# Weight loads on GpSimd, a deeper second-norm prefetch and new stage orders in a fused decoder-layer kernel

**Profile.** One profiled execution on the slowest core, in us unless ns is written; L12 is line 12 of the kernel. 1 busy time (PEld: TensorE's weight loads), 2 busy tenths in 40 slices (PEclk: granted clock), 3 DMA queues, 4 the chain that ended last, 5 costly groups with the idle time before them and its releaser, 6 DMA issues.

```text
span 985.8 us, 16660 instructions
## 1 busy us (share of the span) xinstructions
PE 745.4 (76%) x4848; PEld 440.4 (45%) x4865; DVE 471.0 (48%) x848; ACT 396.8 (40%) x570; POOL 272.0 (28%) x380
## 2 busy tenths in 40 slices
PE   0047489999997675526638989999999999997193
PEld 0024245555553333313324555666666666664051
DVE  4767768778666553434334675322222222221155
ACT  4656556667664433324323534333322233221020
POOL 1443647566653100000000000111111111106623
PEclk9978879999999897767769999999999999998587
DMA  9123323433347875353545334322222222228642
GB/s 363 64 83 107 118 75 97 129 97 93 101 130 227 218 216 186 110 197 100 169 137 167 128 117 151 110 78 79 80 85 85 85 75 77 83 76 288 202 140 85
DMA packets 68134, 128.32 MB, mean 130 GB/s; under 512 B 26416, under 2 KB 26416, under 8 KB 67440
## 3 DMA queue, kind: packets, MB, share of 16 engines
q1 hardware_dynamic: 58560, 96.45, 29.7%
q0 software_dynamic: 9520, 31.20, 10.4%
HBM read 83.06 MB, written 39.58 MB: 124 GB/s over the span
## 4 chain that ended last, share of the span: by engine, by line
PE 52%; DVE 12%; issue 11%; DMA 8%; POOL 5%; another core or an unknown queue 5%; ACT 4%; SPq 1%; POOLq 1%; DVEq 0%; ACTq 0%
PE banks L1458 38%; PE banks L1443 4%; PE banks L1423 3%; PE banks L1450 3%; DMA rows<-hC_d 3%; PE banks L1550 2%; DVE w_lo L1197 2%; DMA w_lo<-yB_d 2%; ACT w_hi L847 1%; POOL w_hi L697 1%; DMA hT<-hB_d 1%; DMA w_hi<-in_x,invT 1%; DVE w_lo L1141 1%; DVE w_hi L1149 1%
## 5 line engine op out<-in xcount | busy, mean ns | idle before, releaser
L1458 PE MATMUL banks<-w_hi,hT 128*128 (+1 forms) x1288 | 320.7, 326 | 10.9 <-issue 3.8
L1458 PE MATMUL banks<-w_lo,hT 128*128 (+1 forms) x644 | 209.9, 326 | 0.0
L1458 PEld LDWEIGHTS banks<-w_hi,hT 128*128 128x128 f16 x1288 | 127.9, 99 | 89.9 <-issue 17.8
L1458 PE MATMUL banks<-w_hi,cpT 128*128 (+1 forms) x426 | 145.9, 397 | 7.0 <-issue 5.6
L900 ACT ACTIVATE cs<-banks 128x352 f32<-128x352 f32 x71 | 32.9, 463 | 203.4 <-PE banks L1458 178.1
L1288 DVE TENSOR_TENSOR cpT<-banks,cpT 128x384 f16<-128x384 f32 x71 | 39.6, 557 | 149.8 <-ACT cpT L905 129.7
L1284 DVE TENSOR_TENSOR cs<-banks,cs 128x352 f32<-128x352 f32 x71 | 37.2, 524 | 151.4 <-ACT cs L900 142.0
L1450 PE MATMUL banks<-eyeH,rows 128*128 128x128 f16 x440 | 36.7, 226 | 81.9 <-DMA rows<-hC_d 67.9
L1423 PE MATMUL banks<-w_hi,w_lo 128*128 128x352 bf16 x384 | 81.4, 325 | 20.2 <-DVE w_lo L1265 10.8
L1458 PE MATMUL banks<-w_lo,cpT 128*128 (+1 forms) x213 | 84.7, 398 | 2.4 <-issue 2.3
L718 POOL COPY idx<-invC 128x1 int32 (+1 forms) x39 | 7.2, 184 | 285.8 <-PE banks L1450 285.8
(11 more groups left out here) (218 smaller groups left out, 1207.0 us busy)
## 6 DMA issues: line engine op xcount, KB each, us to landing
wstage<-in_wmoe SPq DMA_DIRECT2D x40, 544.0 KB, 3.6
yC_d<-yrow SPq DMA_DIRECT2D x39, 256.0 KB, 2.0
w_hi<-x_d SPq DMA_DIRECT2D x20, 256.0 KB, 5.6
yB_d<-yrow SPq DMA_DIRECT2D x19, 256.0 KB, 2.7
hB_d<-rows SPq DMA_DIRECT2D x17, 256.0 KB, 2.2
w_hi<-in_wgate SPq DMA_DIRECT2D x3, 1408.0 KB, 9.7
wstage<-in_ctxt SPq DMA_DIRECT2D x8, 512.0 KB, 3.6
x_d<-w_lo SPq DMA_DIRECT2D x16, 256.0 KB
```

The source lines that it names most:

```text
L1458: mm = pe.matmul(to, a(k, pa), w(k, pw), start=(begins and k == 0 and n == 0), stop=(ends and k == steps - 1 and n == 2))
```

**Starting point.**

- time before: 997.42 us median of 3 runs (984.42 to 999.14)
- time of the profiled execution: 987.48 us
- span of the profiled execution: 985.8 us
- busy: TensorE / VectorE / ScalarE / GpSimd: 745.4 / 471.0 / 396.8 / 272.0 us
- TensorE share, slices of 24.6 us, whole span: 0047489999997675526638989999999999997193
- granted TensorE clock, same slices: 9978879999999897767769999999999999998587
- DMA share, same slices: 9123323433347875353545334322222222228642

**Task.**

```python
x = x + attn(_layernorm(x))          # "L0_attn": bitlinear, swiglu, bitlinear
x = x + xattn(_layernorm(x), tok)    # "L0_xattn": one of 4 experts, chosen by token id
x = x + ffn(_layernorm(x))           # "L0_ffn": top 2 of 8 experts, and a shared expert
# attn: y = bitlinear(x, w_gate); gate, v = split(y); bitlinear(gate*sigmoid(gate)*v, w_down)
#   bitlinear = rms norm, rows rounded to int8 steps, weights to {-1, 0, 1}; inner width 1408
# xattn: y = (silu(h @ W[e].T) * (h @ W[e].T)) @ W[e].T, with the same 512x512 ctx[e] three times
# ffn: sum over the top 2 of softmax(x @ gate_w.T), renormalised in the kernel, of
#      (silu(x @ w_gate[e]) * (x @ w_up[e])) @ w_down[e], inner width 352; shared width 704
...
def _layernorm(x, axis=-1, eps=1e-05):
    m = jnp.mean(x, axis=axis, keepdims=True)
    v = jnp.var(x, axis=axis, keepdims=True)
    return (x - m) / jnp.sqrt(v + eps)
```

**Modification.**

- The 40 loads of C's weight chunks are issued by GpSimd and no longer by SyncE. GpSimd waits in order for the staging buffer, beside its `s_rstd` of S.
- S reads `x1_d` into four buffers (the former `xin` and `xcen` of A) and no longer into two; its load is in round `T - 2` of the tile, and its load of `yB_d` is a stage of its own in the same round. The former buffers' place holds a second `hS`. Slot 6 of the weights, where the four buffers lie, is split only after all of S has been stored.
- SyncE's stages of the drain and of C's first rounds have another order; it waits for finished stores of S at a round `T + 5` and before at `T + 2`. B's store comes a round later.
- At the start SyncE waits for the four `wgate` pieces before it issues `wdown`; GpSimd gathers x one round earlier.
- VectorE, ScalarE and TensorE take their stages in new orders in the rounds of A, in the drain, and where B joins A; router logits' evacuation comes a round later on ScalarE.
- The loops of C's first rounds are unrolled.

```diff
--- before.py
+++ after.py
@@ -221,9 +221,9 @@
-        hS = s9h.take(D, F32)
-        xS = [s9h.take(D, F32) for _ in range(2)]
+        hS = [s9h.take(D, F32) for _ in range(2)]
+        xS = [*xin, *xcen]
...
@@ -453,6 +460,8 @@
+            for k in range(KD):
+                sp.wait_ge(wg_in[k], 16)
...
@@ -492,28 +501,25 @@
                 at = sp.value_load(baseB[0:1, s.t:s.t + 1], min_val=0, max_val=N)
                 sp.dma_start(yB_d[bass.ds(at, P), :], yrow[s.u][:]).then_inc(b_out[s.u], 16)
-            def load_w(s):
-                if isinstance(s.t, int) and s.t < 2:
-                    sp.wait_ge(ctx_lo, CTX_CHUNKS)
+            def s_load(s):
+                if s.t < 4:
+                    sp.wait_ge(x_cen, T)
+                    sp.wait_ge(x_q, covered(s.t + T - 1) if s.t >= 2 else T - 2)
                 else:
-                    sp.wait_ge(wlo_done, s.t - 1)
-                sp.dma_start(wstage[s.u][:], wmoe[bass.ds(s.t * P, P), :]).then_inc(w_in[s.u], 16)
-            def s_load(s):
-                before(sp, s_x2out[s.u], s.h, 1, 16)
-                before(sp, s_h, s.t, 2)
-                if isinstance(s.t, int):
-                    sp.wait_ge(x1_out[s.u], 16 * (s.h + 1))
-                    last_tile = min(s.t + E_B - 1, J_B - 1)
-                    sp.wait_ge(b_out[last_tile % 2], 16 * (last_tile // 2 + 1))
-                sp.dma_start(xS[s.u], tiles(x1_d, s.t)).then_inc(s_x[s.u], 16)
+                    sp.wait_ge(s_x2out[s.t % 4], 16 * (s.t // 4))
+                    sp.wait_ge(s_h, s.t - 3)
+                sp.wait_ge(x1_out[s.u], 16 * (s.h + 1))
+                sp.dma_start(xS[s.t % 4], tiles(x1_d, s.t)).then_inc(s_x[s.t % 4], 16)
+            def s_load_y(s):
                 before(sp, s_x2, s.t, 2)
+                last_tile = min(s.t + E_B - 1, J_B - 1)
+                sp.wait_ge(b_out[last_tile % 2], 16 * (last_tile // 2 + 1))
                 sp.dma_start(yS[s.u], tiles(yB_d, s.t)).then_inc(s_y[s.u], 16)
             def s_storex2(s):
                 sp.wait_ge(s_x2, s.t + 1)
-                sp.dma_start(tiles(x2_d, s.t), xS[s.u]).then_inc(s_x2out[s.u], 16)
+                sp.dma_start(tiles(x2_d, s.t), xS[s.t % 4]).then_inc(s_x2out[s.t % 4], 16)
             def s_storeh(s):
                 sp.wait_ge(s_hi, s.t + 1)
...
@@ -521,18 +527,19 @@
                 sp.dma_start(tiles(hC_d, s.t), rowsS[s.u]).then_inc(s_hout[s.u], 16)
             def s_stored(s):
-                alone(sp, "sp", s_hout[s.u], (s.h + 1) * 16)
-                alone(sp, "sp", s_x2out[s.u], (s.h + 1) * 16)
-            all_b, w_first = (0, J_B), (0, W_ONES)
+                sp.wait_ge(s_hout[s.u], (s.h + 1) * 16)
+                sp.wait_ge(s_x2out[s.t % 4], (s.t // 4 + 1) * 16)
+            all_b = (0, J_B)
             load_ctx_pair = ctx_chunks(load_ctx)
-            stages = [(3, store_x1), (4, b_load, all_b), (B_LAG + 1, b_store, all_b),
-                      (load_ctx_pair[0] - 2, *load_ctx_pair[1:]), (3, store_hb)]
+            b_stages = [(4, b_load, all_b), (B_LAG + 2, b_store, all_b)]
+            s_stages = [(T + 5, s_stored), (T - 2, s_load), (T + 2, s_storeh), (T, s_storex2), (T - 2, s_load_y)]
+            stages = [*b_stages, (3, store_x1), (load_ctx_pair[0] - 2, *load_ctx_pair[1:]), (3, store_hb), *s_stages]
             straight(-3, -1, stages)
             sp.wait_ge(tern_done, KD)
             sp.dma_start(gd, gdown.broadcast_to([P, IA])).then_inc(gd_in, 16)
-            straight(-1, T - 1, stages)
-            straight(T - 1, C0 - 2, [*stages, (W_FROM - 1, load_w, w_first), (T + 2, s_stored), (T, s_storex2), (T + 1, s_storeh), (T - 1, s_load)])
+            straight(-1, T + 3, stages)
+            straight(T + 3, C0 - 2, [*b_stages, *s_stages])
             def c_rows_in(s):
...
@@ -573,19 +580,10 @@
-            twos, ones = w_twos(load_w), w_ones(load_w)
-            w_loads = [(twos[0] - 1, *twos[1:]), (ones[0] - 1, *ones[1:])]
-            s_stages = shifted([(2, s_stored), (0, s_storex2), (1, s_storeh), (-1, s_load)], -S_LAG)
-            c_stages = [(-2, c_rows_in, shared_first), (1, c_store), (0, c_sum_in, shared_first)]
-            to_c = shifted([(4, b_load, all_b), (B_LAG + 1, b_store, all_b), (W_FROM - 1, load_w, w_first)], C0)
-            pipeline(sp, TILES, [*to_c, *s_stages, *w_loads, *c_stages], begin=-2, end=0, loop=False)
-            pipeline(sp, TILES, [w_loads[0], *s_stages, *c_stages], begin=0, end=2, loop=False)
-            for u in range(2):
-                sp.wait_ge(b_out[u], 16 * ((J_B + 1 - u) // 2))
-                sp.wait_ge(x1_out[u], 16 * HALF)
-            pipeline(sp, TILES, [w_loads[0], *s_stages, *c_stages], begin=2, end=W_TWOS - 1)
-            pipeline(sp, TILES, [*w_loads, *s_stages, *c_stages], begin=W_TWOS - 1, end=S_ROUNDS)
-            pipeline(sp, TILES, [w_loads[1], *c_stages], begin=S_ROUNDS, end=R0, kind=(0, R0))
+            late = shifted([*b_stages, *s_stages], C0)
+            c_stages = [(1, c_store), (0, c_sum_in, shared_first)]
+            pipeline(sp, TILES, [(-2, c_rows_in, shared_first), *late, *c_stages], begin=-2, end=S_ROUNDS, loop=False)
+            pipeline(sp, TILES, [(-2, c_rows_in, shared_first), *c_stages], begin=S_ROUNDS, end=R0, kind=(0, R0))
...
@@ -709,9 +707,19 @@
-            straight(-4, C0, [(-4, gather_x), (-2, small_x), (3, small_b), (1, small_g), (0, lambda s: gains(s, 0)),
-                              (2, gather_res), (3, h_lo), (0, lambda s: gains(s, 1)), (T, s_rstd)])
-            pipeline(pool, T, [(S_LAG, s_rstd)], begin=0)
+            def load_w(s):
+                if s.t < 2:
+                    pool.wait_ge(ctx_lo, CTX_CHUNKS)
+                else:
+                    pool.wait_ge(wlo_done, s.t - 1)
+                pool.sem_inc(passed["pool"], 1)
+                pool.dma_start(wstage[s.u][:], wmoe[s.t * P:(s.t + 1) * P, :]).then_inc(w_in[s.u], 16)
+            straight(-5, C0 - 1, [(1, lambda s: gains(s, 1)), (3, small_b), (1, small_g), (0, lambda s: gains(s, 0)), (2, gather_res),
+                                  (-5, gather_x), (-3, small_x), (3, h_lo), (W_FROM - 1, load_w, (0, W_ONES)), (T, s_rstd)])
+            twos, ones = w_twos(load_w), w_ones(load_w)
+            pipeline(pool, TILES, [(twos[0] - 1, *twos[1:]), (ones[0] - 1, *ones[1:]), (S_LAG, s_rstd, whole)],
+                     begin=-1, end=W_TWOS + W_REST - 1, loop=False)
...
@@ -859,10 +867,15 @@
-            stages = [(B_LAG + 1, b_split, all_b), (0, lambda s: silu(s, 0)), (1, square), (B_LAG, b_silu, all_b),
+            stages = [(0, lambda s: silu(s, 0)), (1, square), (0, lambda s: silu(s, 1)), (2, d_evac), (1, dequant_g), (1, d_round),
+                      (0, lambda s: silu(s, 2)), (-1, x_evac), (-1, dequant_x), (0, lambda s: silu(s, 3)), (-2, x_round),
+                      ctx_chunks(ctx_split), (3, h_hi)]
+            merged = [(B_LAG + 1, b_split, all_b), (0, lambda s: silu(s, 0)), (1, square), (B_LAG, b_silu, all_b),
-                      ctx_chunks(ctx_split), (3, h_hi), (0, lambda s: silu(s, 3))]
+                      (3, h_hi), (0, lambda s: silu(s, 3))]
+            drain = [(B_LAG + 1, b_split, all_b), (1, square), (T + 3, s_evac), (B_LAG, b_silu, all_b), (2, d_evac), (1, dequant_g),
+                     (1, d_round), (T + 1, s_split), (W_FROM, split_hi, (0, W_ONES)), (3, h_hi), (B_LAG + 1, b_rows_out, all_b)]
...
@@ -906,15 +919,17 @@
-            pipeline(act, TILES, [*shifted(drain[:-2], C0), (-1, c_evac), *shifted(drain[-2:], C0)], begin=-1, end=0, loop=False)
+            late = shifted(drain, C0)
+            pipeline(act, TILES, [*late[:3], (-1, c_evac), *late[3:]], begin=-1, end=0, loop=False)
-            s_stages = shifted([(1, s_split), (2, s_evac)], -S_LAG)
-            c_stages = [(0, c_silu), (-1, c_evac), *s_stages, (0, c_split)]
-            pipeline(act, TILES, [*c_stages, w_splits[0]], begin=0, end=W_TWOS)
-            pipeline(act, TILES, [*c_stages, w_splits[1]], begin=W_TWOS, end=S_ROUNDS)
+            s_split_late, s_evac_late = shifted([(1, s_split), (3, s_evac)], -S_LAG)
+            c_stages = [(0, c_silu), (-1, c_evac), s_split_late, (0, c_split)]
+            pipeline(act, TILES, [s_evac_late, *c_stages, w_splits[0]], begin=0, end=W_SLOT_6, loop=False)
+            slot_6_free(act)
+            pipeline(act, TILES, [s_evac_late, *c_stages, *w_splits], begin=W_SLOT_6, end=S_ROUNDS, loop=False)
...
@@ -1224,13 +1239,13 @@
-                before(dve, s_hi, s.t, 1)
-                before(dve, s_lo, s.t, 1)
-                dve.tensor_scalar(hS, xS[s.u], mv2[s.u][:, 0:1], rstd2[s.u][:], ALU.subtract, ALU.mult).then_inc(s_h, 1)
+                before(dve, s_hi, s.t, 2)
+                before(dve, s_lo, s.t, 2)
+                dve.tensor_scalar(hS[s.u], xS[s.t % 4], mv2[s.u][:, 0:1], rstd2[s.u][:], ALU.subtract, ALU.mult).then_inc(s_h, 1)
-                dve.tensor_tensor(rowsS[s.u][:, D:2 * D], hS, rowsS[s.u][:, 0:D], ALU.subtract).then_inc(s_lo, 1)
```

(48 more changed lines are left out.)

**Effect.** The kernel now needs 9.9% less time.

The changed kernel takes 893.55 us (median of 10 runs, 888.57 to 897.26) against 991.49 us (10 runs) for the kernel before: ratio 0.9008, 95% interval 0.897 to 0.9047.

The account below looks back on a forecast made before the run. No engine was taken as full: waits through SyncE's queue bound C's first rounds. Savings of 45 us there, 8 us in the first rounds and 2 us in B's drain sum to 55 us, giving 942 us, range 915 to 972.

Parts of the forecast that it names:

- The bottleneck and its direction: C's first rounds: waits chain through SyncE's queue, loads late behind weight loads awaiting VectorE's split; faster by over 2% 0.88.
- The term of C's rounds: C's first rounds: two loads leave the chain, 17.7 us a round becomes 11 to 12, saving some 45 us over eight.
- the hand-overs: C's first rounds: some 4 us a round added to 7.6 us of the fullest engine.
- The term of A's rounds: First rounds: x_int first shortens TensorE's 26.7 us wait for rounded x; only 8 us counted, VectorE busy 18.0 of 25.
- The drain: Drain of B: SyncE's new order gives perhaps 2 us.
- The rival: GpSimd's queue serializes load, norm, split; rounds near 17 us, unrolled code eats start's gain; about 1000 us; within 2% 0.08.

**Why the prediction was wrong.**

The main cause, good for half of the measured 98 us by itself, is that the weight loads left SyncE's queue, which executes in order. With that part alone in the kernel before, the time fell from 988.78 to 939.66 us (ratio 0.9504, 0.9438 to 0.9569), and C's first ten rounds fell from 145.6 to 91.1 us, where the whole change reaches 83.2. SyncE had waited 82.2 us for VectorE's weight split, and loads and stores whose data had long been ready stood behind those waits. The rest comes for the most part from the start and the rounds of A (20.4 us between the two traces) and from the drain (18.7).

- **The bottleneck and its direction were right.** The prediction read two DMA loads in series in each pair of rounds (35.4 us) and put them down to weight loads ahead of them in SyncE's queue. The kernel with only the weight loads moved shows it: TensorE's wait for hC_d falls from 67.9 to 10.8 us, and VectorE's for yB_d from 45.2 us to nothing. Of the first, an estimated 8.5 us (five loads that land 1.7 us sooner by the medians) is faster landing; the rest is that the loads are issued earlier.
- **The range was missed, at 942 us (915 to 972) against 893.55 us,** through three terms that were all too small: 45 us for C's first rounds (62.4 in the traces), 8 us for the start and A's rounds (20.4) and 2 us for B's drain (18.7). Another 6 us is the kernel before, at 997.42 us in the runs that the prediction had and at 991.49 in all ten.
- **The term of C's rounds: the hand-overs were set too high.** The prediction added "some 4 us of hand-overs" to 7.6 us of the fullest engine, 11 to 12 us a round over eight rounds. Measured are 8.3 us a round over ten rounds, 83.2 / 10, with TensorE busy 7.0 of them (70.3 us between the two silus, where it was 77.3 before): what lies beyond the fullest engine is 1.3 us and not 4. Over the first eight rounds alone the time fell from 125.8 to 68.6 us, 57 us where 45 were forecast. TensorE's own 7.6 us were read at a clock of 0.67 to 0.77, which came with the gaps (0.98 in the changed kernel, almost all at the upper of the levels 1.2 and 2.4 GHz), but that is the small part, 0.6 us a round. Two rounds more of the same stretch, which the prediction did not count, brought the other 5 us.
- **The term of A's rounds: VectorE's load was taken for a limit.** TensorE waited 26.7 us for the rounded x, VectorE was busy 18.0 of 25 us, and only 8 us were counted. VectorE then went to 21.6 us of 25. Put back, the orders of A and of the start cost 18.5 us (912.05 against 893.55), and the 26.7 us of waiting return; 4.8 us of it is the first product, from 48.7 to 43.9 us. The 26.7 us did not all become time: in the same stretch TensorE then waited 21.6 us for the swiglu, where it had been 9.3. How the start's part divides between the later wdown load and the new orders was not tried.
- **The drain was passed over.** The prediction gave it 2 us, with SyncE's new order; it measured 18.7. Its gain does not come from the moved weight loads (alone they leave 110.9 us against 104.4). Two other parts bear on it. With S's loads one round later the drain went from 85.7 to 100.3 us and the kernel to 903.79 us (with S's reads and stores wholly as before, to 107.2 us and 908.15 us). With the engines' orders in the drain put back it went to 99 us and the kernel to 899.62 us, 6 us by the medians, which the intervals do not clear of zero. Which of the two held up the drain before is open: neither was tried alone in that kernel, whose chain there has no load of S in it.
- **The parts overlap.** With the weight loads put back on SyncE the kernel took 911.22 us, only 18 us more, where adding them alone had saved 49. In C's first rounds either remedy brings most of the 62.4 us: moving the blocking wait away alone 54.5, all the rest of the change without it 40.2. That the second is due to S's loads being issued further ahead is likely, since no engine waits for yB_d in that kernel, but it was not tried alone. So undoing a part measures less than doing it alone, and neither number is "the share" of the part.
- **The rival did not happen.** GpSimd does wait 67.4 us for the split, and its norm does stand behind the loads, but VectorE's wait for that norm is 15.4 us in ten rounds, 1.5 a round.

**What to carry to other kernels.**

A queue that issues DMAs in order is a resource of its own: look at what its longest wait is for, and at which transfers stand behind that wait though their data is ready. Give the stream with the slow wait to another queue, or try putting the urgent loads further ahead of it. Here the first alone took 54.5 us of 62.4 in the stretch, and undoing it in the whole change gave back only 22: test a part both alone and undone. When forecasting such a stretch, start from the fullest engine's busy time and add hand-overs only where a row shows one on the path (1.3 us a round here, not 4). Then look at every stretch that the change reorders, not only at the largest: the start, A's rounds and the drain gave 39 us here, where 10 were counted.

**What the runs showed of the hardware.**

- The same 40 loads cost more to issue from GpSimd (533 ns median, 528 to 715) than from SyncE (336 ns), with another 0.53 us of "issue" in the chain before each, where SyncE's has 0.02. That is some 0.7 us more for a load, and the kernel is still 49 us quicker with them there.
- The granted clock of TensorE follows its gaps: 0.74 over C's first ten rounds before, 0.93 with only the weight loads moved, 0.87 with them put back, and 0.98 in the changed kernel, for the same matmuls. The Trainium skill, "TensorE: Matmul & The Clock Gate", section "What's actually happening", says that the throttled state is the default and activity releases it; the traces agree (0.74 with the gaps, 0.98 without).
- A load of 544 KB issued from GpSimd took 6.06 us from issue to landing at 256 GB/s of total traffic. Medians over C's first ten rounds: with the weight loads moved to GpSimd alone (227 GB/s of traffic) they land in 4.9 us and SyncE's 256 KB loads of hC_d in 4.1 us; in the kernel before, where SyncE issues both (146 GB/s), it is 3.6 and 5.8 us. The other issuer, its other DMA queue and the new moments of issue changed together, and are not separated.
